# A fused GNN block: P V made for a pair of batches behind the scores, gamma's factor on GpSimd, o kept in SBUF, new orders

### What does this kernel compute?

```python
# x [64,128,256], adj [128,128]; H = 8, hd = 32
qkv = (x @ w_qkv).reshape(b, n, 3, H, hd).transpose(2, 0, 3, 1, 4)
q, k, v = qkv[0], qkv[1], qkv[2]
attn = jnp.einsum('bhnd,bhmd->bhnm', q, k) * scale
attn = jnp.where(adj[None, None] == 0, -jnp.inf, attn)
attn = jax.nn.softmax(attn, axis=-1)
o = jnp.einsum('bhnm,bhmd->bhnd', attn, v).transpose(0, 2, 1, 3).reshape(b, n, d)
o = o @ w_proj + b_proj
l0 = o + ((o - mean(o)) * rsqrt(var(o) + 1e-5) * ln_gamma + ln_beta)
x = layernorm(x + l0)
y = jnp.einsum('nm,bmd->bnd', adj, x)
x = layernorm(x + (jnp.einsum('bnd,do->bno', y, weight) + bias))
```

### Which lines change?

- `attend` makes P V for two batches at once into the two halves of `oy_bank`, and in the loop it stands right behind `scores_of` (it stood once behind `transform` and once ahead of `scores_of`). The high and low part of o, and o whole near the end, are made for two batches by one instruction.
- The factor `1 + gamma * rstd` moves from ScalarE to GpSimd. The power for o's variance is taken in the same instruction as those of t and u (128x3) for most batches, and no longer by one of its own.
- The projection with its bias goes to `o_sb` in SBUF, so the projection of the next batch waits for `o_made` and no longer for `t_made`; statistics, scaling and the addition of x read SBUF.
- The order of the calls on all engines is new; in the loop `aggregate`, `transform` and the last normalisation stand one batch later than before. The head order of the scores is 0, 1, 3, 2.

```diff
@@ gpsimd
+                if b + 1 < ALONE:
+                    pool.wait_ge(o_moments, b + 2)
+                nc.gpsimd.tensor_tensor(tu_rstd[:, b % MR, :, 0], tu_mv[:, b % MR, :, 1], minus_half[:],
                                         ALU.pow).then_inc(tu_rstd_made, 1)
+            def o_factor(b):
...
+                if 0 < b < ALONE:
+                    pool.wait_ge(tu_rstd_made, b)
+                    rstd = tu_rstd[:, (b - 1) % MR, 2]
+                else:
+                    pool.wait_ge(o_rstd_made, max(b - ALONE + 1, 0) + 1)
+                    rstd = o_rstd[:, b % SR]
+                nc.gpsimd.tensor_scalar(o_mult[:, b % PR], gamma_b[:], rstd, 1.0, ALU.mult, ALU.add).then_inc(o_mult_made, 1)
@@ scalar
             def o_high_part(b):
-                act.wait_ge(pv_done, b + 1)
-                nc.scalar.activation(o_t_hi[:, b % PR], oy_bank[:, 0:D].rearrange("p (c n) -> p c n", c=KC),
-                                     ACT.Copy).then_inc(ot_hi_made, 1)
+                act.wait_ge(pv_done, b + 2)
+                nc.scalar.activation(o_t_hi[:, b % PR:b % PR + 2], oy_bank[:].rearrange("p (a c n) -> p a c n", a=2, c=KC),
+                                     ACT.Copy).then_inc(ot_hi_made, 2)
...
-            def o_factor(b):
-                if b == 0:
-                    act.wait_ge(gamma_in, 16)
-                act.wait_ge(o_rstd_made, b + 1)
-                nc.scalar.activation(o_mult[:, b % PR], gamma_b[:], ACT.Copy, bias=1.0, scale=o_rstd[:, b % SR]).then_inc(o_mult_made, 1)
@@ vector
-                nc.vector.tensor_tensor(w_bank[:, 0:D], w_bank[:, 0:D], b_proj_c[:], ALU.add).then_inc(o_made, 1)
+                nc.vector.tensor_tensor(o_sb[:, b % PR], w_bank[:, 0:D], b_proj_c[:], ALU.add).then_inc(o_made, 1)
...
-                nc.vector.tensor_tensor(w_bank[:, 0:D], w_bank[:, 0:D], o_mult[:, b % PR], ALU.mult).then_inc(o_scaled, 1)
+                nc.vector.tensor_tensor(o_sb[:, b % PR], o_sb[:, b % PR], o_mult[:, b % PR], ALU.mult).then_inc(o_scaled, 1)
@@ tensor
             def attend(b):
...
-                for c in range(KC):
+                for a, c in itertools.product(range(2), range(KC)):
                     for j in range(HC):
                         first = 32 * (HC * c + j)
-                        last = nc.tensor.matmul(oy_bank[32 * j:32 * j + 32, c * N:c * N + N], v_sb[:, b % VR, first:first + 32],
-                                                probs_t[:, b % PR, j, c], start=True, stop=True)
-                last.then_inc(pv_done, 1)
+                        last = nc.tensor.matmul(oy_bank[32 * j:32 * j + 32, D * a + N * c:D * a + N * c + N],
+                                                v_sb[:, (b + a) % VR, first:first + 32],
+                                                probs_t[:, (b + a) % PR, j, c], start=True, stop=True)
+                last.then_inc(pv_done, 2)
```

More of the change, by code:

```diff
@@ L157, in _ @@
             load_x(3)
-            for t in range(-6, B + 9):
+            for t in range(-6, B + 11):
                 if t % 2 == 1 and XR <= (t + 2 * XR + 1) // 2 < PAIRS:
@@ L264, in _ @@
[L264 to L269, removed]
             add_beta(3)
             add_beta(4)
+            x_t_high(5)
+            normalise_probs(1, 3)
+            o_power(0)
+            o_factor(0)
             normalise_probs(0, 4)
-            tu_power(1)
-            o_power(2)
             normalise_probs(0, 5)
+            tu_power(0)
+            o_factor(1)
+            bias_x1(0)
@@ L276, in _ @@
+            add_beta(5)
             normalise_probs(1, 4)
             for t in range(8, B - 6, 2):
+                add_beta(t - 2)
+                normalise_probs(1, t - 3)
+                tu_power(t - 7)
+                normalise_probs(0, t - 2)
+                o_factor(t - 6)
+                x_t_low(t // 2 + 1)
+                add_beta(t - 1)
+                x_t_high(t // 2 + 2)
+                normalise_probs(0, t - 1)
                 bias_x1(t - 7)
-                add_beta(t - 3)
@@ L292, in _ @@
             normalise_probs(1, 55)
+            tu_power(51)
+            o_factor(52)
+            normalise_probs(1, 56)
+            normalise_probs(0, 56)
             bias_x1(51)
+            add_beta(56)
+            tu_power(52)
+            o_factor(53)
+            add_beta(57)
+            normalise_probs(0, 57)
+            add_beta(58)
+            normalise_probs(1, 57)
+            add_beta(59)
+            normalise_probs(0, 58)
+            tu_power(53)
+            o_factor(54)
@@ L323, in _ @@
             tu_power(56)
-            normalise_probs(0, 60)
+            o_factor(57)
+            add_beta(62)
+            normalise_probs(1, 61)
+            bias_x1(56)
+            normalise_probs(0, 61)
+            tu_power(57)
             o_power(58)
-            bias_x1(56)
-            tu_power(57)
-            normalise_probs(1, 60)
+            bias_x1(57)
+            o_factor(58)
             o_power(59)
-            normalise_probs(0, 61)
+            o_factor(59)
+            normalise_probs(0, 62)
@@ L349, in _ @@
             bias_x1(60)
+            o_power(62)
+            o_factor(62)
+            add_beta(63)
+            o_power(63)
+            o_factor(63)
+            t_power(62)
             bias_x1(61)
-            t_power(62)
-            o_power(63)
+            bias_x1(62)
+            t_power(63)
+            bias_x1(63)
             u_power(58)
-            t_power(63)
             u_power(59)
-            bias_x1(62)
-            bias_x1(63)
             u_power(60)
@@ L474, in _ @@
-            evict_values(5)
-            exps(0, 3)
-            evict_probs(0, kq_bank, 1)
+            exps(2, 3)
             evict_probs(1, v_bank, 1)
[L478 to L481, removed]
             exps(1, 3)
             evict_k_or_q(5)
+            exps(0, 3)
+            exps(3, 3)
+            evict_probs(0, kq_bank, 2)
+            o_high_part(0)
+            evict_values(5)
+            exps(2, 4)
+            exps(3, 4)
@@ L498, in _ @@
-            y_high_part(0)
-            exps(3, 4)
             exps(2, 5)
-            exps(1, 5)
             exps(0, 5)
             evict_k_or_q(7)
-            exps(3, 5)
-            o_high_part(3)
+            exps(1, 5)
+            o_high_part(2)
             evict_probs(0, kq_bank, 4)
-            o_factor(2)
+            gnn_high_part()
+            exps(3, 6)
+            exps(1, 6)
+            exps(0, 6)
+            evict_k_or_q(8)
+            exps(1, 7)
             for t in range(8, B - 6, 2):
+                evict_values(t - 1)
+                evict_probs(0, kq_bank, t - 3)
+                exps(2, t - 2)
@@ L570, in _ @@
[L570 to L576 removed]
+                y_high_part(t - 7)
+                evict_probs(1, v_bank, t - 3)
+                evict_probs(0, kq_bank, t - 2)
+                exps(0, t)
+                o_high_part(t - 4)
+                exps(1, t)
+                exps(3, t)
+                normalise_u(t - 8)
+                evict_k_or_q(t + 2)
@@ new lines, in _ @@
+                exps(1, t + 1)
+            evict_values(57)
+            evict_probs(0, kq_bank, 55)
+            y_high_part(50)
+            evict_values(58)
+            exps(2, 56)
+            exps(3, 57)
+            exps(2, 57)
+            evict_k_or_q(59)
+            evict_probs(1, v_bank, 54)
+            exps(0, 57)
+            evict_probs(1, v_bank, 55)
+            y_high_part(51)
+            exps(1, 58)
+            evict_values(59)
+            normalise_u(49)
+            evict_probs(0, kq_bank, 56)
@@ new lines, in _ @@
+            o_high_part(54)
+            exps(3, 58)
+            exps(0, 58)
+            exps(1, 59)
+            evict_values(60)
+            evict_k_or_q(60)
+            exps(2, 58)
+            evict_probs(1, v_bank, 56)
+            evict_probs(0, kq_bank, 57)
+            exps(3, 59)
+            evict_probs(1, v_bank, 57)
+            exps(2, 59)
+            y_high_part(52)
+            exps(0, 59)
+            evict_values(61)
+            evict_k_or_q(61)
+            y_high_part(53)
@@ L577, in _ @@
+            evict_probs(0, kq_bank, 58)
+            normalise_u(50)
+            o_high_part(56)
+            exps(3, 60)
+            exps(0, 60)
+            exps(2, 60)
+            evict_k_or_q(62)
+            exps(1, 60)
+            y_high_part(54)
+            exps(0, 61)
             evict_values(62)
-            evict_probs(0, kq_bank, 58)
-            exps(0, 60)
+            evict_probs(0, kq_bank, 59)
+            normalise_u(51)
             evict_probs(1, v_bank, 58)
+            exps(1, 61)
@@ L794, in _ @@
-            center_w_gnn(0)
-            mask_and_min(3, 2)
-            mask_and_min(0, 2)
+            make_mask()
+            mask_and_min(1, 0)
+            mask_and_min(0, 0)
+            mask_and_min(2, 0)
+            mask_and_min(3, 0)
+            center_w_proj(0)
+            invert_sums(0, 0)
+            mask_and_min(3, 1)
```

(227 more changed lines are left out.)

831 lines of the change are left out of this document (282 added, 549 removed).

### What does the profiler show before the change?

One profiled execution on the slowest core, in us unless ns is written; L12 is line 12 of the kernel. 1 busy time (PEld: TensorE's weight loads), 2 busy tenths in 40 slices (PEclk: granted clock), 3 DMA queues, 4 the chain that ended last, 5 costly groups with the idle time before them and its releaser, 6 DMA issues.

```text
span 424.4 us, 14858 instructions
## 1 busy us (share of the span) xinstructions
PE 411.3 (97%) x4736; PEld 378.9 (89%) x4736; DVE 389.3 (92%) x2004; ACT 391.2 (92%) x1544; POOL 360.7 (85%) x461
## 2 busy tenths in 40 slices
PE   9999999999999999999999999999999999999784
PEld 8788999999999999999999999999999999898663
DVE  3898999999999999999999999999999999999985
ACT  4899999999999999999999999999999999989874
POOL 5778798888899888889988888988888897886975
PEclk9999999999999999999999999999999999999999
DMA  8801121122222112222211222221222110010012
GB/s 239 246 26 52 52 77 53 38 76 76 64 76 76 47 46 75 77 64 77 74 38 56 76 76 64 76 70 39 60 78 70 44 52 15 21 33 25 2 39 100
DMA packets 24829, 28.09 MB, mean 66 GB/s; under 512 B 2224, under 2 KB 20656, under 8 KB 24752
## 3 DMA queue, kind: packets, MB, share of 16 engines
q1 hardware_dynamic: 24752, 27.14, 21.6%
HBM read 18.74 MB, written 8.39 MB: 64 GB/s over the span
## 4 chain that ended last, share of the span: by engine, by line
PE 78%; ACT 8%; DVE 6%; POOL 4%; issue 3%; POOLq 0%; DVEq 0%; ACTq 0%
PE v_bank L1092 18%; PE kq_bank L1092 18%; PE w_bank L1092 9%; PE s_bank L1133 7%; PE oy_bank L1151 7%; PE kq_bank L1141 6%; PE v_bank L1141 5%; PE oy_bank L1167 5%; ACT probs L375 5%; DVE s_bank L707 1%; ACT probs_t L397 1%; PE w_bank L1085 1%; DVE x L758 1%; POOL x_bias L233 1%; POOL probs L187 1%
## 5 line engine op out<-in xcount | busy, mean ns | idle before, releaser
L375 ACT ACTIVATE probs<-s_bank,neg_max 128x128 f32<-128x128 f32 x512 | 187.7, 399 | 3.0 <-DVE neg_max L707 2.9
L187 POOL TENSOR_TENSOR probs<-probs,row_inv 128x512 f32<-128x512 f32 x128 | 134.4, 1051 | 3.8 <-DVE row_inv L715 3.6
L707 DVE CUSTOM_DVE_ANT_0 s_bank<-s_bank,block_add 128x128 f32<-128x128 f32 x512 | 135.0, 312 | 1.8 <-PE s_bank L1133 1.7
L375 ACT ACTIVATION_READ_ACCUMULATOR probs<-s_bank,neg_max 128x1 f32 x512 | 122.5, 239 | 0.0
L209 POOL TENSOR_TENSOR tu_rstd<-tu_mv,minus_half 128x2 f32<-128x2 f32 x60 | 42.7, 711 | 36.0 <-DVE tu_mv L754 34.1
L707 DVE DVE_READ_ACCUMULATOR2_ANT neg_max<- 128x1 f32 x512 | 72.5, 142 | 0.0
L1092 PE MATMUL kq_bank<-xt_hi,wqkv_hi 128*128 128x256 f32 x248 | 55.8, 306 | 0.5 <-ACT probs_t L397 0.3
L1092 PE MATMUL kq_bank<-xt_hi,wqkv_lo 128*128 128x256 f32 x248 | 49.7, 282 | 0.0
L1092 PE MATMUL kq_bank<-xt_lo,wqkv_hi 128*128 128x256 f32 x248 | 49.6, 281 | 0.0
L241 POOL TENSOR_TENSOR xb<-x_in,beta_b 128x256 f32<-128x256 f32 x64 | 46.9, 735 | 2.5 <-DMA x_in<-in_x 2.5
L226 POOL TENSOR_TENSOR o_rstd<-o_mv,minus_half 128x1 f32<-128x1 f32 x64 | 39.3, 613 | 9.9 <-DVE o_mv L737 9.8
(11 more groups left out here) (98 smaller groups left out, 1166.2 us busy)
## 6 DMA issues: line engine op xcount, KB each, us to landing
xt_in<-in_x_cols SPq DMA_DIRECT2D x32, 256.0 KB, 3.6
x_in<-in_x SPq DMA_DIRECT2D x32, 256.0 KB, 2.9
result<-out_sb SPq DMA_DIRECT2D x64, 128.0 KB, 2.4
wqkv<-in_L_gnn_w_qkv SPq DMA_DIRECT2D x3, 256.0 KB, 3.3
wproj<-in_L_gnn_w_proj SPq DMA_DIRECT2D x1, 256.0 KB, 5.0
wgnn<-in_L_gnn_weight SPq DMA_DIRECT2D x1, 256.0 KB, 8.0
b_proj_b<-in_L_gnn_b_proj SPq DMA_DIRECT2D x1, 128.0 KB, 5.6
beta_b<-in_L_gnn_ln_beta SPq DMA_DIRECT2D x1, 128.0 KB, 5.6
```

What stands on the lines that cost most here:

```text
L187: nc.gpsimd.tensor_tensor(p, p, row_inv[:, b % SR, 2 * i:2 * i + 2, :, None].to_broadcast([128, 2, KC, N]), ALU.mult).then_inc(normed[i], 1)
L375: last = nc.scalar.activation(probs[:, b % PR, j, c], s_bank[j][:, D * (b % 2) + N * c:D * (b % 2) + N * c + N], ACT.Exp, bias=neg_max[:, ...
L707: last = nc.vector.tensor_tensor_reduce(out=s, in0=s, in1=block_add[:], scale=-SCALE, scalar=HUGE, op0=ALU.add, op1=ALU.min, accum_out=neg ...
```

### How fast was the old version?

| | |
|---|---|
| time, median of 3 | 426.58 us (426.51 to 426.92) |
| profiled execution | 426.23 us, span 424.4 us, granted clock 0.998 |
| busy in the span | PE 411.3 (97%), DVE 389.3 (92%), ACT 391.2 (92%), POOL 360.7 (85%) |
| PE busy by stretch | 0 to 20 us: 18.21; 20 to 45: 24.45; 60 to 360: 300.00; 360 to 380: 19.81; 380 to 400: 18.19; 400 to 412: 9.96; 412 to 424.4: 5.89 |
| `scores_of(62, 2)`, the last scores | starts at 393.10 us |
| ACT o_mult<-gamma_b,o_rstd, x64 | 33.6 us, mean 526 ns |
| ACT o_t_hi<-oy_bank, x58 | 24.7 us, mean 426 ns |
| ACT k_t<-kq_bank, 128x512, x31 | mean 624 ns |
| POOL x_bias<-x,b_gnn_c, 128x256, x64 | mean 737 ns |
| POOL tu_rstd, 128x2 and 128x1 | mean 711 ns and 549 ns |
| DVE o_t_lo<-oy_bank,o_t_hi, x58 | mean 420 ns |

### Faster or slower?

The edit cost 6.9% of the run time.

The kernel after takes 456.3 us (median of 4, 455.78 to 456.68) against 426.54 us before on the same chip: ratio 1.0695, 95% interval 1.0676 to 1.0713. It is 7% slower, 30 us, and lies outside the range of the prediction.

A forecast was written before the change was run, and what follows sets the result against it. The prediction took TensorE to set the pace in the loop: 426.6 us before, less 7.5 us for its order over 25 loop bodies and 1 us at the end, made 418.1 us; predicted 418 us, range 411.5 to 424.5.

The forecast's parts named there:

- VectorE stays near 11.6 us a pair: In the loop, VectorE's work stays near 11.6 us a pair, so it can follow at about 12.1 us.
- TensorE sets the pace, and its order is worth 0.3 us a pair: In the loop, TensorE is the limit; its new order saves 0.3 us a pair, 7.5 us over 25 loop bodies.
- four runs of fp32r products fewer: On TensorE in the loop, three runs a pair instead of seven; counted as about 4 x 0.08 us saved.
- taken back only 0.1 us: On TensorE, 0.1 us subtracted from the 0.41 us gain for more places where transposes and plain fp32 products follow each other.
- ScalarE's relief is worth nothing by itself: In the loop, load taken off ScalarE, over 1 us a pair, gains nothing by itself, as TensorE sets the pace.
- GpSimd fits, with little slack; as the pace it would make 431 us: GpSimd needs near 11.6 of 12.1 us a pair; rival: it paces at 12.6, about 431 us; chance of slower 0.08.
- The end of the kernel: Behind 380 us, later products of two more batches fill TensorE's waits, one more batch is left; 1 us gain.

### Why was the prediction wrong?

I forecast 418 us; the kernel takes 456.3 us, 7.0% slower than the 426.5 us before (ratio 1.0695, 1.0676 to 1.0713).

**Main cause.** Certain VectorE instructions stand still until the GpSimd instruction beside them, if it works on large SBUF operands, is over. Three of VectorE's instructions on 128x256 elements grew: the normalisation of t from 442 to 924 ns, the scaling of o from 443 to 661, the addition of x from 422 to 572. Times 64 batches that is 54 us on VectorE, which becomes the engine without a gap: 99% busy in the loop, standing still included, with 13.41 us a pair of batches in place of 12.43. Over 25 loop bodies that is 24.5 of the 30 us; the rest arises ahead of and behind the loop and was not broken down. With the three put in a form that reads one SBUF operand and also writes out a sum, GpSimd doing all its work, the changed kernel took 418.4 us. With GpSimd's normalisation of the probabilities replaced by powers of nearly the same length (1025 for 1086 ns), which touch only four elements a partition, and VectorE's instructions untouched, it took 418.2 us.

**The step that failed: "VectorE stays near 11.6 us a pair".** I took its instructions at the durations of the trace before and treated the place of an operand as neutral. (The trace before has 94.55% of 12.43 us, 11.75 us a pair.) VectorE needed 99.0% of 13.41 us, 13.3 us. Two things make up the difference. The first was run alone in both kernels, the second was undone alone in the changed one:

- Gone to SBUF, o gives the scaling and the addition of x two SBUF operands each. This alone, in the kernel before, cost 5.1% (448.3 us). In the changed kernel, giving them one SBUF operand each brought 456.3 down to 439.8 us.
- The new orders put the normalisation of t, from SBUF to SBUF in both kernels, beside GpSimd's normalisation of the probabilities: 29 times when that was already under way (0.88 us), and 24 times when the two started together (1.20 us). Before, it ran 28 times beside the separate power of o (0.44 us) and 27 times beside the end of the addition of beta (0.40 us). The joint power took the first place away. With this instruction alone in the form that also writes out a sum, the changed kernel took 426.0 us, 30 us less.

The two do not add up (30 and 16 us, together 38 us) because at 418 us TensorE is again the limit (busy for all of 100 us of the loop). How the 30 us divide between the joint power and the rest of the orders stays open: with the power of o taken apart again the kernel took 452.5 us, and the instruction fell only to 812 ns, as the split did not bring the old places back.

What could have warned me was in the trace before: the normalisation of t mostly took 0.41 us beside the power of o, but 0.89 us in the three cases where it began beside the normalisation of the probabilities. A mean of 442 ns hid it. The Trainium skill states the rule in "SBUF — State Buffer", section "Who interferes with whom": the port pair that VectorE and GpSimd share goes to one instruction for its whole length. The traces agree where GpSimd's operands are large: VectorE's instruction ends 0.15 us (one operand, SBUF to SBUF) or 0.28 us (two SBUF operands) behind GpSimd's. For GpSimd's powers on one to four elements a partition they do not: those read SBUF too, and beside one of 1.03 us the normalisation of t took 0.40 us.

**"TensorE sets the pace, and its order is worth 0.3 us a pair"**: the changed kernel did not reach it, and the size was right in part by luck. With VectorE's three instructions relieved, TensorE was busy without a gap and a pair took 12.14 us, 0.29 us less than 12.43, and the kernel 418.4 us. By distances between starts, four runs of fp32r products fewer gave 0.34 us, about as counted. P V of two batches at once gave 0.14 us that I had not counted, and no fp32r product stands ahead of P V any longer (twice 0.09 us). But the four groups of transposes took 1.76 us a pair in place of 1.42, the entry into the scores' tiles among them, and I had taken back only 0.1 us.

**"ScalarE's relief is worth nothing by itself"**: nothing here speaks against it, but the relief was not run alone. ScalarE's busy share fell from 92% to 82% of the span, and it waited for VectorE's mask for 12.6 of 100 us.

**"GpSimd fits, with little slack; as the pace it would make 431 us"**: GpSimd's own bill held where VectorE did not hold it up (11.6 us a pair forecast, 92.69% of 12.14 us, 11.3 us, with VectorE's three relieved). In the changed kernel it was 12.1 of 13.41 us, and GpSimd was not the pace: with 97% busy, in the run with powers for the probabilities, the kernel took 418.2 us. It was the wrong rival for how the kernel could get slower. GpSimd's harm lay in the large SBUF operands that it works on, not in how long it is busy.

**The end of the kernel**: 1 us of gain could not be seen in the slow kernel. In the relieved one 25 loop bodies at 0.29 us make 7.3 us of the 8.1 us gained against before, which leaves 0.8 us for the rest; this is a difference of small numbers and not shown by itself.

Keeping o in the projection's bank under the new orders was not tried.

### What carries over to other kernels?

When an operand of VectorE moves from PSUM to SBUF, count the SBUF operands: with two of them, or in a tensor-scalar form from SBUF to SBUF, the instruction here ended 0.15 to 0.28 us behind the GpSimd instruction beside it whenever that one, on large SBUF operands, would have outlasted it. Look at such instructions one by one with GpSimd's timeline, not by their mean; the price changes with the order alone (442 to 924 ns here). Where both engines are nearly full, keep one operand in PSUM (0.45 us in place of 1.00 beside the same GpSimd instruction), use a form that was not held here, or place these instructions beside GpSimd work on few elements.

### What did the runs show of the hardware?

- GpSimd's powers on a few elements a partition did not shut out VectorE: beside a power of 128x4, which runs 1025 ns, the normalisation of t took 0.40 us and the scaling of o 0.40 us.
- The tensor-scalar form that also writes a sum took 0.47 us for the normalisation of t beside any GpSimd instruction, and another 0.08 us for the read of the sum. The plain form took 0.40 us in undisturbed places and 1.20 us at worst: on 256 elements it has 0.15 us to win here, and 0.65 us to lose.
- The exclusion costs GpSimd too: its addition of beta took 886 ns in the changed kernel and 738 ns with VectorE's three instructions relieved, its cast of x 775 and 619 ns.
- Where VectorE's instruction was held, it ended 0.28 us behind GpSimd's with two SBUF operands and 0.15 us behind with one in the SBUF to SBUF form, very evenly over all cases.
